# Decoder block on one core: GpSimd's dequantization and second key remainder kept until the last MLP norm is made, the last query block moved ahead, x handled first at the beginning

## The chip, the cores and the metric

The kernel runs on one core of one Trainium2 chip. The metric is the time of one launch in microseconds on the device. Five engines work side by side, each through its own queue of instructions in the order in which they are written: TensorE (`nc.tensor`, PE in the profile), VectorE (`nc.vector`, DVE), ScalarE (`nc.scalar`, ACT), GpSimd (`nc.gpsimd`, POOL) and SyncE (SP, which here only issues transfers). They meet only at semaphores: `.then_inc(s, 1)` raises one when an instruction is done, `wait_ge(s, n)` holds an engine's queue until it has reached n. An engine that waits holds back everything written behind the wait.

## The reference

x is (2, 1024, 256), that is 2048 tokens of 256 numbers, and a context of 77 rows for each of the two batches. Three residual parts follow one another, each ended by a layer norm:

```python
def mixer_block(hidden_states, ...):
    h = rmsnorm(hidden_states, norm_w)
    h = mamba2_mixer(h, ...)        # in_proj, causal conv of 4 taps + silu, softplus(dt), scan, gated rmsnorm, out_proj
    h = hidden_states + h
    residual = h
    h = rmsnorm(h, post_norm_w)
    h = down_w(silu(gate_w(h)) * up_w(h))
    return residual + h

x = _layernorm(x + mixer_block(x, ...))
x = _layernorm(x + cross_attention(x, ctx_1024, ...))   # 16 heads of 16, softmax over 77 keys
x = _layernorm(x + ffn(x, ...))                          # int32 weights / 127, hidden 768
```

## The kernel before

Everything stays on the core: `stream` holds all 2048 tokens as 16 tiles of 128 (partition = token), handled in 4 blocks of 4 tiles. The stages are the projection and convolution of the mixer (four blocks, 0 to 107 us), the scan (16 steps, a step for each tile), the MLP (four blocks), the attention (a loop over 16 tiles, software-pipelined over three of them) and the FFN (four blocks). The order of the work is written out by hand: each of the five engines has one function, and the order of its calls is its queue.

Most products are made in three parts. A float matrix is split into a "high" part, rounded to the fast matmul type, and a "low" part, the remainder; ScalarE makes the high part, VectorE or GpSimd subtracts to get the low one, and TensorE runs high x high, high x low and low x high (`split_product`, line 1518). So every input of a projection passes through three engines: TensorE transposes it into PSUM, ScalarE copies the high part out, VectorE subtracts.

Names that the change touches:

- At the beginning `square_x(0)` (line 780) has ScalarE square the first four tiles of x with a running sum, `rms_x` (553) has GpSimd turn the sums into 1/rms, `norm_first_x` (1093) has VectorE scale the tiles into `hs`, and `transpose_input(0)` (1600) has TensorE transpose them. `split_input_high` (806) and `split_low` (1125) split the result into `x_high` and `x_low`, which lie in the region `parts`. Meanwhile `split_win_high` (788, ScalarE) and `split_win_low` (1084, VectorE) split the projection's weights `win` in six pieces: the B and C columns for both halves k of the depth, then the X columns, then the Z columns. `fill_conv` (1561) runs the convolution's projection.
- Ahead of the scan GpSimd computes softplus and the log decay step by step (618); when it has signalled `log_decay_ready`, TensorE computes the decay sums (`edges`, 1655).
- Between the MLP and the attention, `down_sums` and `down_norm` (1305, 1319, VectorE) add the residual to the last block of the MLP and normalize it. Each block of queries is transposed (`transpose_query`, 1774), split (`drain_query` on ScalarE, `query_low` on VectorE), projected (`queries`, 1793), and given its bias: `add_bias` (1007, ScalarE) writes the high part into `q_pairs`, `add_bias_low` (1389, VectorE) the remainder. Blocks 0 to 2 are done ahead of the attention loop. Block 3, the last to be normalized, is transposed and drained in the loop's tile 0 and projected in its tile 1.
- GpSimd's queue at that place is `keys_remainder(0)`, the rstd of the last MLP block, `keys_remainder(1)` (747), and then the dequantization of the FFN's integer weights, three multiplications of 128x1536 (line 760).
- In the loop `score` (1408) has VectorE take the maximum over the keys and subtract it, for one half of the heads at a time; `exponentials` (1042) is ScalarE's.

## Time and profile before

| | us |
|---|---|
| median of 3 runs | 577.4 (575.68 to 579.3) |
| profiled execution | 574.48 |
| its span, first to last instruction | 572.8 |
| TensorE busy | 510.1 (89%) |
| VectorE busy | 391.4 (68%) |
| ScalarE busy | 271.5 (47%) |
| GpSimd busy | 239.3 (42%) |
| mean granted TensorE clock | 0.965 of full |

Busy times are shares of the span in which an instruction of the engine is running. Matmuls are pipelined, so a busy TensorE is not one at its peak; the chain of work that ended last, and the waits on it, say more than the shares.

### The profile page before, as it was taken

What the parts mean: (1) busy time and instruction counts of PE and PEld (TensorE: products, weight loads), DVE (VectorE), ACT (ScalarE), POOL (GpSimd) and SP (SyncE); (2) the same over time, 40 slices, a digit from 0 to 9 for tenths busy, and PEclk for the clock granted to TensorE, in tenths of its full rate; (3) what the DMA queues carried; (4) which work ended last, traced back from release to release, by engine and by line L of the source; (5) the groups of instructions that cost most, each with busy time, mean ns of one, the idle gap of its engine ahead of it and who ended that gap; (6) DMA issues with size and microseconds to landing.
All of it is one profiled execution on the core that took longest, in us unless ns stands there. A gap on an engine that the chain in (4) does not pass through costs nothing.

```text
span 572.8 us, 8960 instructions
## 1 busy us (share of the span) xinstructions
PE 510.1 (89%) x3140; PEld 434.4 (76%) x3140; DVE 391.4 (68%) x672; ACT 271.5 (47%) x533; POOL 239.3 (42%) x233
## 2 busy tenths in 40 slices
PE   1988899599999996899999993799999989999994
PEld 1877788466777775689889882699899868888884
DVE  2738865677999999756854778777897454646333
ACT  5786467634444446653431662556655342314140
POOL 1442022899998885434341452000520033334151
PEclk9998999699999998899999996899999999999998
DMA  8100320200000003300000000000000000101011
GB/s 313 41 2 2 35 34 2 101 1 1 0 0 0 0 0 106 151 0 1 2 1 1 1 0 1 0 2 2 1 2 1 1 0 2 38 1 38 1 37 37
DMA packets 12172, 13.70 MB, mean 24 GB/s; under 512 B 5482, under 2 KB 10346, under 8 KB 11882
## 3 DMA queue, kind: packets, MB, share of 16 engines
q1 hardware_dynamic: 12138, 13.25, 7.4%
q8 instruction: 21, 0.34, 0.2%
q14 instruction: 13, 0.11, 0.1%
HBM read 10.35 MB, written 2.26 MB: 22 GB/s over the span
## 4 chain that ended last, share of the span: by engine, by line
PE 70%; DVE 13%; ACT 5%; POOL 5%; issue 4%; DMA 1%; DVEq 0%; POOLq 0%; SPq 0%; ACTq 0%
PE psum L1513 50%; PE psum L1833 6%; PE psum L1708 4%; PE psum L1820 3%; DVE stream L1325 2%; DVE q_pairs L1395 2%; DVE work L1238 2%; PE psum L1554 1%; DMA wide<-in_win 1%; POOL work L670 1%; PE psum L1722 1%; ACT psum L925 1%; PE psum L1596 1%; POOL act_low L724 1%; DVE hT_low L1129 1%
## 5 line engine op out<-in xcount | busy, mean ns | idle before, releaser
L724 POOL TENSOR_TENSOR act_low<-late,act_high 128x512 fp32r<-128x512 f32 x44 | 57.0, 1295 | 71.0 <-ACT act_high L970 71.0
L962 ACT ACTIVATE late<-psum 128x512 f32<-128x512 f32 (+1 forms) x48 | 28.6, 597 | 81.4 <-PE psum L1513 81.2
L1339 DVE TENSOR_TENSOR late<-late,psum 128x512 f32<-128x512 f32 x44 | 30.0, 685 | 42.5 <-PE psum L1513 39.8
L1154 DVE SCALAR_TENSOR_TENSOR work<-psum,vec,work 128x509 f32<-128x509 f32 (+2 forms) x72 | 48.3, 739 | 0.0
L538 POOL TENSOR_SCALAR block_in_rstd<-cross_mean_var 128x4 f32<-128x4 f32 x4 | 0.8, 194 | 107.0 <-DVE cross_mean_var L1454 106.8
L970 ACT CAST act_high<-late 128x512 fp32r<-128x512 f32 (+1 forms) x48 | 29.5, 615 | 31.3 <-PE psum L1513 23.8
L1046 ACT ACTIVATE prob<-prob 128x616 f32<-128x616 f32 x32 | 23.0, 718 | 42.0 <-DVE prob L1420 42.0
L1708 PEld LDWEIGHTS psum<-work 128*128 128x128 f32 x256 | 29.8, 191 | 14.7 <-DVE work L1238 12.8
L1310 DVE TENSOR_TENSOR late<-psum,stream 128x256 f32<-128x256 f32 x32 | 13.4, 423 | 40.0 <-PE psum L1513 33.3
L1833 PEld LDWEIGHTS psum<-values,probT 128*128 128x128 f32 (+1 forms) x320 | 36.9, 191 | 3.6 <-ACT probT L1039 3.5
L1513 PE MATMUL psum<-work 128*128 128x512 f32 (+2 forms) x86 | 37.0, 532 | 2.9 <-ACT work L923 2.1
L1833 PE MATMUL psum<-values,probT 128*128 128x51 f32 (+2 forms) x320 | 38.6, 277 | 0.5 <-ACT probT L1039 0.5
L1513 PE MATMUL psum<-hT_high,ffn_gu_high 128*128 128x512 f32 x96 | 37.8, 394 | 0.5 <-DVE stream L1444 0.5
L1513 PE MATMUL psum<-hT_high,mlp_gu_high 128*128 128x512 f32 x88 | 35.8, 407 | 2.4 <-DVE hT_low L1129 1.9
L1513 PE MATMUL psum<-hT_high,ffn_gu_low 128*128 128x512 f32 x96 | 37.5, 390 | 0.0
L1513 PE MATMUL psum<-hT_low,ffn_gu_high 128*128 128x512 f32 x96 | 37.4, 390 | 0.0
L654 POOL TENSOR_SCALAR_AFFINE_SELECT parts<-work 128x2048 fp32r<-128x2048 f32 x16 | 35.9, 2243 | 2.1
L1513 PE MATMUL psum<-hT_high,mlp_gu_low 128*128 128x512 f32 x88 | 35.2, 400 | 0.0
L1513 PE MATMUL psum<-hT_low,mlp_gu_high 128*128 128x512 f32 x88 | 35.2, 400 | 0.0
L1708 PE MATMUL psum<-work 128*128 128x64 f32 x256 | 31.6, 277 | 2.4 <-issue 0.9
L1416 DVE TENSOR_REDUCE late<-psum 128x8 f32<-128x616 f32 x32 | 25.4, 794 | 9.9 <-PE psum L1513 9.7
L908 ACT COPY mixed<-psum 128x256 f32 (+1 forms) x16 | 6.0, 374 | 49.0 <-PE psum L1513 49.0
(218 smaller groups left out, 1594.4 us busy)
## 6 DMA issues: line engine op xcount, KB each, us to landing
stream<-in_x SPq DMA_DIRECT2D x4, 512.0 KB, 7.8
out<-late SPq DMA_DIRECT2D x4, 512.0 KB, 2.9
ffn_gu<-in_ffn_gu SPq DMA_DIRECT2D x1, 1536.0 KB, 8.5
mlp_gu<-in_mlp_gu SPq DMA_DIRECT2D x1, 1408.0 KB, 5.9
wide<-in_win SPq DMA_DIRECT2D x1, 768.0 KB, 5.7
mlp_down<-in_mlp_down SPq DMA_DIRECT2D x1, 768.0 KB, 4.2
ffn_down<-in_ffn_down SPq DMA_DIRECT2D x1, 768.0 KB, 9.8
keys<-keys SPq DMA_DIRECT2D x4, 154.0 KB
```

Of the source, the lines that this page charges most:

```text
L654: nc.gpsimd.affine_select(out=a_upper.rearrange("p a h t -> p (a h) t"), in_=per_head(a_step.rearrange("p a h -> p (a h)"), P), compare_op ...
L724: nc.gpsimd.tensor_tensor(act_low[:, m, :], act[:, m % 2, :], act_high[:, m, :].bitcast(f32), ALU.subtract).then_inc(p.act_ready, 1)
L962: nc.scalar.activation(silu_gate[0:rows, m % 2, :], bank(2 + 2 * (m % 2))[0:rows], ACT.Silu) \
L970: nc.scalar.copy(act_high[0:rows, m, :], act[0:rows, m % 2, :]).then_inc(p.act_high_ready, 1)
L1046: nc.scalar.activation(prob[:, n % 2, heads, :], prob[:, n % 2, heads, :], ACT.Exp, scale=float(HD) ** -0.5) \
L1154: nc.vector.scalar_tensor_tensor(conv[:, m + u, shift:], psum[:, at + 512 * u:at + 512 * u + BLOCK - shift], conv_w[:, conv_place[m + u], ...
L1339: nc.vector.tensor_tensor(act[:, m % 2, :], silu_gate[:, m % 2, :], bank(3 + 2 * (m % 2)), ALU.mult) \
L1416: nc.vector.tensor_reduce(top, scores, AX.X, ALU.max).then_inc(max_ready, 1)
L1513: last = nc.tensor.matmul(out, lhsT, rhs, start=k == 0, stop=k == len(pairs) - 1)
L1708: last = nc.tensor.matmul(bank(4)[:, h * HEAD_DIM:(h + 1) * HEAD_DIM], decay[:, h, :], xdt[:, h, :], start=True, stop=True)
L1820: last = nc.tensor.transpose(bank(4 + f % 2)[0:rows, k * P:(k + 1) * P], flat[:, begin:begin + rows], ident)
L1833: last = nc.tensor.matmul(bank(6)[:, at:at + count * VW], probT[0:rows, j, :], values[b][0:rows, j, 0:count, :].rearrange("p h e -> p (h e)"),
```

## The change

Four edits:

1. GpSimd waits for `mlp.normed` to reach 16, that is for the last normalization of the MLP's last block, before `keys_remainder(1)` and all that follows it.
2. The last query block is transposed, split and drained between blocks 1 and 2 instead of in tile 0 of the attention loop; it is projected behind the first scores of tile 0, and gets its bias in tile 0 instead of in tile 1.
3. At the beginning ScalarE squares tiles 0 and 1 and VectorE tiles 2 and 3 (a product and a sum); VectorE normalizes x ahead of the remainders of the weights; ScalarE splits only the B and C columns before it drains x and the X columns after it.
4. TensorE gets a function `keep_warm`, matmuls on ones whose result nobody reads: seven ahead of the first transposes, two behind them, five ahead of the decay sums of the scan. They write to banks 7 and 0, which nobody uses then.

```diff
@@ gpsimd
             keys_remainder(0)
             out_rstd(mlp, BLOCKS - 1)
+            pool.wait_ge(mlp.normed, TILES)
             keys_remainder(1)
@@ scalar
-            square_x(0)
+            act_e.wait_ge(x_loaded[0], 16)
+            for t in range(BLOCK_TILES // 2):
+                nc.scalar.activation(hs[:, t, :], stream[:, t, :], ACT.Square, accum_out=x_ss[:, t:t + 1])                     .then_inc(x_squared, 1)
             act_e.wait_ge(vec_loaded, 16)
             act_e.wait_ge(win_conv_loaded, 16)
-            split_win_high(WIN_SPLITS[0:2 * KD])
+            split_win_high(WIN_SPLITS[0:KD])
...
             split_input_high(0)
+            split_win_high(WIN_SPLITS[KD:2 * KD])
             act_e.wait_ge(win_z_loaded, 16)
...
             drain_query(2)
-            add_bias(1), add_bias(2)
+            add_bias(1)
+            drain_query(BLOCKS - 1)
+            add_bias(2)
...
                 if n < TILES:
-                    exponentials(n, 0)
                     if n == 0:
-                        drain_query(BLOCKS - 1)
-                    if n == 1:
                         add_bias(BLOCKS - 1)
-                    exponentials(n, 1)
+                    exponentials(n, 0), exponentials(n, 1)
@@ vector
+            last_tiles = slice(BLOCK_TILES // 2, BLOCK_TILES)
+            dve.wait_ge(x_loaded[0], 16)
+            nc.vector.tensor_tensor(hs[:, last_tiles, :], stream[:, last_tiles, :], stream[:, last_tiles, :],
+                                    ALU.mult).then_inc(x_normed, 1)
+            dve.wait_ge(x_normed, 1)
+            nc.vector.tensor_reduce(x_ss[:, last_tiles], hs[:, last_tiles, :], AX.X, ALU.add)                 .then_inc(x_squared, 2)
+            norm_first_x()
             dve.wait_ge(vec_loaded, 16)
             dve.wait_ge(win_conv_loaded, 16)
             split_win_low(range(KD))
-            norm_first_x()
...
             down_norm(mlp, BLOCKS - 1, to_stream)
-            add_bias_low(1), add_bias_low(2)
+            add_bias_low(1)
+            query_low(BLOCKS - 1)
+            add_bias_low(2)
...
                 if n == 0:
-                    query_low(BLOCKS - 1)
-                if n == 1:
                     add_bias_low(BLOCKS - 1)
@@ tensor
+            def keep_warm(k, count):
+
+                spare = v_sb[0].rearrange("p h e -> p (h e)")
+                for _ in range(count):
+                    nc.tensor.matmul(bank(k, DIM), spare[:, 0:P], spare[:, 0:DIM], start=True, stop=True)
+
+            pe.wait_ge(memory_set, 2)
+            keep_warm(7, 7)
             transpose_input(0)
+            keep_warm(7, 2)
...
+            pe.wait_ge(z_drained, TILES)
+            keep_warm(0, 5)
             pe.wait_ge(log_decay_ready, 1)
...
-            queries(1), queries(2)
+            queries(1)
+            pe.wait_ge(mlp.summed, TILES)
+            transpose_query(BLOCKS - 1)
+            queries(2)
...
                 if n == 0:
-                    pe.wait_ge(mlp.summed, TILES)
-                    transpose_query(BLOCKS - 1)
-                if n == 1:
                     queries(BLOCKS - 1)
```

How the queues change at the three places that matter. First ScalarE at the start of the program, before (`act`: a table load, the squares of x, then pieces of the weights `win_high` and the high part of x in `parts`):

```order
L785 ACT_TABLE_LOAD
L785 ACTIVATE work,x_ss<-stream 128x256 x4
L791 ACTIVATE win_high<-wide,vec 128x256 x2
L791 ACTIVATE win_high<-wide,vec 128x512 x2
L812 CAST parts<-psum 128x512 x2
L791 ACTIVATE win_high<-wide,vec 128x520 x2
```

and after:

```order
L797 ACT_TABLE_LOAD
L797 ACTIVATE hs,x_ss<-stream 128x256 x2
L792 ACTIVATE win_high<-wide,vec 128x256 x2
L815 CAST parts<-psum 128x512 x2
L792 ACTIVATE win_high<-wide,vec 128x512 x2
L792 ACTIVATE win_high<-wide,vec 128x520 x2
```

Two squares are gone, and the two pieces of 512 columns moved behind the high part of x. VectorE at the same place, before (`win_low` is the weights' remainder, `hs` the normalized x, `parts` the remainder of its transpose):

```order
L1089 SCALAR_TENSOR_TENSOR win_low<-wide,vec,win_high 128x256 x2
L1097 TENSOR_SCALAR hs<-stream,x_rstd 128x256 x4
L1129 TENSOR_TENSOR parts<-psum,parts 128x512 x2
L1089 SCALAR_TENSOR_TENSOR win_low<-wide,vec,win_high 128x512 x2
L1089 SCALAR_TENSOR_TENSOR win_low<-wide,vec,win_high 128x520 x2
```

and after:

```order
L1124 TENSOR_TENSOR hs<-stream 128x512
L1127 TENSOR_REDUCE x_ss<-hs 128x2
L1100 TENSOR_SCALAR hs<-stream,x_rstd 128x256 x4
L1092 SCALAR_TENSOR_TENSOR win_low<-wide,vec,win_high 128x256 x2
L1138 TENSOR_TENSOR parts<-psum,parts 128x512 x2
```

The product and sum of two tiles are new at the head, and the normalization stands ahead of the weights' remainders. Third, VectorE between the MLP and the attention, before (`stream` the normalization of the last MLP block, `q_pairs` the bias remainders, four for each block, `hT_low` the split of a query block, `late` and `prob` the scores):

```order
L1129 TENSOR_TENSOR hT_low<-psum,hT_high 128x512 x2
L1325 TENSOR_SCALAR stream<-late,block_mean_var,block_rstd 128x256 x4
L1395 SCALAR_TENSOR_TENSOR q_pairs<-psum,vec,q_pairs 64x512 x8
L1416 TENSOR_REDUCE late<-psum 128x8
L1420 TENSOR_TENSOR prob<-psum,late 128x616
L1129 TENSOR_TENSOR hT_low<-psum,hT_high 128x512 x2
L1416 TENSOR_REDUCE late<-psum 128x8
L1420 TENSOR_TENSOR prob<-psum,late 128x616
L1416 TENSOR_REDUCE late<-psum 128x8
L1420 TENSOR_TENSOR prob<-psum,late 128x616
L1395 SCALAR_TENSOR_TENSOR q_pairs<-psum,vec,q_pairs 64x512 x4
```

and after:

```order
L1138 TENSOR_TENSOR hT_low<-psum,hT_high 128x512 x2
L1334 TENSOR_SCALAR stream<-late,block_mean_var,block_rstd 128x256 x4
L1404 SCALAR_TENSOR_TENSOR q_pairs<-psum,vec,q_pairs 64x512 x4
L1138 TENSOR_TENSOR hT_low<-psum,hT_high 128x512 x2
L1404 SCALAR_TENSOR_TENSOR q_pairs<-psum,vec,q_pairs 64x512 x4
L1427 TENSOR_REDUCE late<-psum 128x8
L1431 TENSOR_TENSOR prob<-psum,late 128x616
L1404 SCALAR_TENSOR_TENSOR q_pairs<-psum,vec,q_pairs 64x512 x4
```

The split of block 3 moved from behind the first score to between the bias remainders of blocks 1 and 2, and the bias remainders of block 3 from behind the third score to behind the first. GpSimd's row of instructions is the same in both.

## Rows read from the trace of the kernel before

**Rows 1.** The page's part 4: shares of the chain that ended last, by engine.

```profile
PE 70%; DVE 13%; ACT 5%; POOL 5%; issue 4%; DMA 1%; DVEq 0%; POOLq 0%; SPq 0%; ACTq 0%
```

**Rows 2.** The chain in order of time, 339 to 367: start us, us, what.

```profile
339.33 7.37 DVE stream L1325 x4
...
346.73 0.74 DVE q_pairs L1395
...
352.98 0.81 DVE late L1416
...
356.01 1.30 DVE hT_low L1129 x2
...
357.35 5.37 PE psum L1513 x12
...
365.86 0.81 DVE prob L1420
```

**Rows 3.** Timeline, 6 to 24: start, us, engine, line, what [idle before <-releaser].

```profile
6.93 1.02 POOL L542 TENSOR_TENSOR x_rstd<-x_rstd,half_power 128x4 f32<-128x4 f32 x1
...
8.11 2.13 ACT L791 ACTIVATE win_high<-wide,vec 128x256 fp32r<-128x256 f32 x4 [1.63 <-DMA wide<-in_win]
...
10.05 1.94 PE L1607 MATMUL psum<-con,hs 128*128 128x128 f32 x8 [10.05 <-DVE hs L1097]
11.82 1.07 ACT L812 CAST parts<-psum 128x512 fp32r<-128x512 f32 x2 [1.58 <-PE psum L1607]
...
13.85 1.22 PE L1513 MATMUL psum<-parts,win_high 128*128 128x512 f32 x2 [1.85 <-DVE parts L1129]
...
18.67 0.78 ACT L820 ACTIVATE work<-psum,vec 128x512 f32<-128x512 f32 x1 [1.07 <-PE psum L1513]
...
22.91 0.78 ACT L820 ACTIVATE work<-psum,vec 128x512 f32<-128x512 f32 x1 [0.62 <-PE psum L1513]
```

**Rows 4.** Timeline of POOL: folding of wout, second keys, dequantization, next rstd.

```profile
19.79 1.86 POOL L588 TENSOR_SCALAR wide<-wide,vec 128x256 f32<-128x256 f32 x4
...
339.26 2.86 POOL L750 TENSOR_TENSOR keys_low<-keys,keys_high 128x1232 fp32r<-128x1232 f32 x1
342.07 3.01 POOL L760 TENSOR_SCALAR ffn_gu<-ffn_gu 128x1536 f32<-128x1536 int32 x2
345.05 1.50 POOL L760 TENSOR_SCALAR ffn_down<-ffn_down 128x1536 f32<-128x1536 int32 x1
407.63 0.19 POOL L538 TENSOR_SCALAR block_in_rstd<-cross_mean_var 128x4 f32<-128x4 f32 x1 [61.08 <-DVE cross_mean_var L1454]
```

**Rows 5.** Timeline of DVE at the kernel's end: the last block's normalization.

```profile
568.04 1.38 DVE L1325 TENSOR_SCALAR late<-late,block_mean_var,block_rstd 128x256 f32<-128x256 f32 x4 [1.41 <-POOL block_rstd L542]
```

**Rows 6.** Line 1154, the convolution's taps: duration ns min/median/max, first and last start.

```profile
L1154 DVE SCALAR_TENSOR_TENSOR work<-psum,vec,work x72: 730/740/744, 19.6 to 107.9; 128x509 f32<-128x509 f32 x24, 128x510 f32<-128x510 f32 x24, 128x511 f32<-128x511 f32 x24
```

**Rows 7.** Timelines of ACT and PE between the MLP and the attention.

```profile
338.82 5.65 ACT L1012 ACTIVATE q_pairs<-psum,vec 64x512 fp32r<-64x512 f32 x8 [0.71 <-PE psum L1513]
...
342.59 0.39 PE L1513 MATMUL psum<-hT_high,wq_low 128*128 128x512 f32 x1
...
353.00 0.62 PE L1513 MATMUL psum<-keys_high,q_pairs 128*128 128x308 f32 x1 [5.14 <-DVE q_pairs L1395]
```

**Rows 8.** Two windows: us, busy of PE, PEld, DVE, ACT, POOL; granted clock; DMA.

```profile
353.00:362.20 9.20, 7.64 (x19) 5.83 (x20) 6.35 (x9) 4.27 (x7) 0.00 (x0) 0.50 0.01 2
...
369.00:405.00 36.00, 35.97 (x296) 34.51 (x296) 28.68 (x52) 21.38 (x40) 0.00 (x0) 1.00 0.00 1
```

**Rows 9.** Groups by line: PE's plain f32 matmuls of 256 columns.

```profile
L1513 PE MATMUL psum<-work 128*77 128x256 f32 x8 | 1.9, 379 | 0.0
```

**Rows 10.** Timelines of PE and POOL ahead of the scan.

```profile
102.53 1.77 PE L1554 MATMUL psum<-con,work 128*128 128x128 f32 x8 [2.12 <-ACT work L843]
107.32 1.65 PE L1655 MATMUL psum<-work,con 128*128 128x128 f32 x6 [3.02 <-POOL hs L641]
...
112.45 0.20 POOL L652 COPY work<-hs 128x16 f32<-128x16 f32 x1 [0.92 <-PE psum L1513]
```

More of the change, by code:

```diff
@@ L1604, in transpose_input @@
                     for t in range(BLOCK_TILES):
-                        pe.wait_ge(x_normed, t + 1)
+                        pe.wait_ge(x_normed, t + 2)
                         for k in range(KD):
```

## The prediction

> **What bounds the kernel now.** The page's chain of work that ended last is 70% TensorE, 13% VectorE and 5% each of ScalarE and GpSimd [rows 1]. What can be won without less matmul work is therefore the time in which TensorE waits, and the chain in order of time shows two such places that the change touches. The larger lies between the MLP and the attention. Once the last block's rstd is there, four VectorE normalizations take 7.37 us from 339.33, eight bias remainders take until 352.98, then come the first score, the remainder of the last query block (356.01), and its projection on TensorE, 5.37 us for 12 matmuls [rows 2]. The other is the beginning: no matmul of the convolution starts before 13.85, and ScalarE and VectorE spend 8 to 13.8 on two things in turn, weights and x [rows 3].
>
> **POOL's work kept back.** The four normalizations (128x256, f32, SBUF to SBUF) run from 339.33 to 346.69. GpSimd runs the second keys' remainder and the three dequantizations from 339.26 to 346.55, back to back [rows 4]. Each of the four seems held until a GpSimd instruction ends. The same four instructions at the kernel's end, with GpSimd idle, take 1.38 us [rows 5]. With the wait on `mlp.normed` GpSimd starts only after the fourth, so this term is 7.37 - 1.38 = 6.0 us, all of it on the chain.
>
> What the wait queues: behind it on GpSimd stand `keys_remainder(1)` (2.86 us), three dequantizations (3.01 and 1.50) and `ffn_in_rstd(0)`. They shift from 339.3-346.6 to about 340.8-348.1. Their readers come tens of us later: `keys_high/low` of batch 1 at query tile 8 of 16, the dequantized weights at tile 6, and GpSimd did nothing more until 407.6 in the trace of before [rows 4]. So the delay costs nothing; the cover would have to shrink by over 30 us before it did.
>
> The 7.3 us of GpSimd now lie beside other VectorE work: the bias remainders of block 1, the split of block 3 and the bias remainders of block 2. All of these read one operand from PSUM. No row shows them beside GpSimd. The nearest is the convolution's instruction (one operand PSUM, one SBUF, like the bias remainder): 72 of them, the first of them beside GpSimd's folding of wout from 19.79 and most alone, took 730 to 744 ns [rows 4, 6]. I take zero; the other end is that each is held as the normalizations were, 6.0 us lost again. The Trainium skill ("SBUF — State Buffer", Who interferes with whom) says that a VectorE instruction with at most one SBUF input, outside the two-port modes, does not contend with GpSimd; by it the price is zero too, and the x*x product at the beginning, which has two SBUF inputs, would be the exposed one, but GpSimd's memsets are over by then.
>
> **Last query block moved ahead.** Before, VectorE needs the score of tile 0 (352.98) first, then waits for ScalarE to drain block 3, and TensorE, idle for 5.1 us before 353.0, projects it at half clock: 0.50 granted from 353.0 to 362.2, the lower of its two levels, 1.2 GHz [rows 2, 7, 8]. After, I lay the queues out from the traced durations. Normalized at 340.7; TensorE has finished `queries(1)` at 340.0 and waits 0.7 us, transposes block 3 in 0.9 (340.8-341.7), then does `queries(2)` in 2.8 (341.7-344.5; half of the 5.37 that such a projection took at half clock, and the last of the 24 matmuls of blocks 1 and 2 started at 342.59 in before). ScalarE finishes the four bias drains of block 1 at 341.65 (8 in 5.65 us from 338.82) [rows 7], drains block 3 until 342.75, and block 2's bias until 345.9. VectorE: bias remainders of block 1 340.7-343.8 (4 at 0.78), split of block 3 343.8-345.1 (1.30), remainders of block 2 345.1-348.2, score of tile 0 348.2-349.85. `queries(3)` follows on TensorE at 345.1-347.9, with the clock still up. Then remainders of block 3 until 352.95, and three more half scores of 1.63 us until 357.85. In before the matching end, of the fourth half score, is 366.67 [rows 2]. The whole stretch is 366.67 - 357.85 = 8.8 us shorter, of which 6.0 is the term above and 2.8 the move. The Exp table load, hidden behind the bias remainders in before, now follows the bias drains of block 3 (349.4-350.7); it delays the first exponential by 1 us but not the second, which VectorE sets.
>
> The wait added here stands in TensorE's queue: `queries(2)` and the first scores stand behind the transposes of block 3, about 1.6 us later than before. VectorE, which needs them, is busy until 345.1, so nothing is lost.
>
> Against this: after `queries(3)` TensorE has little to do from 350.5 to 354.6, and the gap of 5.1 us in before ended at half clock [rows 7, 8]. At half clock the first one or two attention steps would cost up to 2.5 us; at full clock none. I take 1.2, so this region gives 7.6 us (6.3 to 8.8).
>
> **The beginning.** VectorE squares two of the four tiles and ScalarE the other two (ScalarE took four in turn, and the rstd was done at 7.95); the normalization of x no longer stands behind the weight remainders (TensorE could start on its first tile at 10.05, 2.1 us after the rstd); ScalarE splits only the B and C columns (the two 256-wide of the four from 8.11, estimate 0.9 us) before it drains x [rows 3]. Estimate: rstd between 7.1 (half of the squares' time gone) and 7.95 (nothing gained), the four normalizations up to 1.4 us more (as in [rows 5]), the last transposes behind them by 0.4 at full clock and by up to 1.1 at half (1.94 us for the eight in before). ScalarE's own splits last until 9.0, so it drains x from 9.0 to 9.8 instead of 11.82; VectorE's remainder and the first convolution matmul follow as before, 2.0 us later: 11.0 to 11.8 instead of 13.85.
>
> What is late next is ScalarE: X and Z columns, the four squares of block 1, the bias taps and a table load are still in turn. Its idle times before 11.82, 18.67 and 22.91 were 1.58, 1.07 and 0.62, all waits for TensorE [rows 3]. They sum to 3.3, about the most the stage can give; the least, from the 11.8, is 2.0. I take 3.0. From 24 to 340 us the same instructions wait on each other in the same way, and I find nothing there that holds on to an absolute time.
>
> The seven warming matmuls ahead of the transposes: a plain f32 one of 256 columns is two records, 8 records took 1.9 us, so 0.48 us each at full clock and 0.95 at half [rows 9]: 3.3 to 6.7 us from about 1.2. They end by 7.9 at the worst, when the first tile is ready at 7.5 at the earliest; price 0 to 0.4. Their yield is that the convolution need not start at half clock (its first two took 1.22 us, 0.61 each [rows 3]), but with ScalarE behind it, that time is already inside the 3.0.
>
> **Five warming matmuls ahead of the mixer.** TensorE reaches them after the tokens of block 3 (102.53, at half clock: 1.77 us for eight) and is otherwise idle until 107.32. They take 2.4 to 4.8 us from 104.3, so at half clock they overrun the wait by up to 1.8 us. What follows at half clock (edges, tokens, decay, 5.1 us) becomes about 2.5 shorter. But GpSimd sat idle only 0.92 us for it at 112.45 [rows 10] and is the slower neighbour in the scan. Worth 0 to 0.9; I take 0.3.
>
> **Sum.** 7.6 + 3.0 + 0.3 = 10.9 us. The profiled execution took 574.48 us (span 572.8, and 1.7 around it), so 563.6 us on its own base; the median shown is 577.4, 2.9 above it, which gives 566.5. I predict 566.
>
> **Rivals.** (a) GpSimd's work keeps costing: the bias remainders are held like the normalizations, or the normalizations are slow for another reason. Then the 6.0 comes back, and 4.9 is left: 572.5. For it speaks that no row shows these forms together; against it the 72 even durations. (b) The head start of 3.0 is given back at a later wait, or the clock falls in another gap of the projection stage: 7.9 is left, 569.5. (c) The clock. From 369 to 405 TensorE is busy for 35.97 of 36 us at the full clock [rows 8], so a stretch of the attention at half clock takes up to twice as long and loses half its length. If the quiet spot at 350.5 sends the engine to half clock and it stays there, 22 us use up all of the 10.9; from there on the kernel is slower, at 60 us by 30 - 10.9 = 19, 596. What the rows show against it: in before the engine was at half clock from 353.0 and back by 362.2, with 12 matmuls in an unbroken row from 357.35 [rows 2, 8]. The Trainium skill ("TensorE: Matmul & The Clock Gate", The HAM clock gate) puts the ramp's penalty under 1% of a typical span; by that the loss here would stay below 5.7 us, an estimate from that page, and the kernel faster still.
>
> **How the numbers follow.** The forecast has 0.74, (a) 0.10, (b) 0.12, (c) 0.04. The forecast alone spans about 562.5 to 568.5 (region ends 6.3 and 8.8, beginning 2.0 to 3.3, mixer 0 to 0.9, and 1 us of base to either side). The range takes in (b) and leaves out (a) and (c): 561.5 to 571. A measurement of this kernel tells about 1%, 5.8 us, from no change. Faster by more than that are the forecast and (b), 0.86; within it (a), 0.10; slower (c), 0.04.
>
> **What would show it.** Four normalizations of about 1.4 us together with GpSimd's keys remainder starting behind them; bias remainders still at 0.75 each beside GpSimd; block 3's projection of about 2.8 us at full clock ahead of tile 0's scores; the first convolution matmul near 11; the mixer's first steps unchanged within a microsecond. The forecast is wrong if the bias remainders lengthen, if the granted clock stays at half after the first attention steps, or if the 3 us of the beginning are gone by the time the MLP starts.

## The result and the profile after

The changed kernel takes 562.28 us (median of 4 runs, 561.99 to 563.97) beside 576.72 us for the kernel before (4 runs, 575.68 to 579.3): a ratio of 0.9748, with an interval of 0.9719 to 0.9777. It is faster, by 14.4 us on the medians. The prediction was 566.0, with 561.5 to 571.0 as its range. The profiled executions, one of each, are 562.29 (span 560.6) and 574.48 (span 572.8), 12.2 us apart. The sum of the prediction, 10.9, was made against the second. Of all the executions below one counts as slow, the slowest of the kernel with the beginning alone (578.52): it stands in that kernel's list and in no ratio or fit.

GpSimd marks the stages with its rstd instructions. Three of them in the kernel before, then the same in the changed kernel (start, us, engine, line, what):

```profile
36.30 0.19 POOL L538 TENSOR_SCALAR x_rstd<-x_ss 128x4 f32<-128x4 f32 x1 [13.54 <-ACT work L785]
...
338.00 0.19 POOL L538 TENSOR_SCALAR block_rstd<-block_mean_var 128x4 f32<-128x4 f32 x1 [3.60 <-DVE block_mean_var L1303]
...
465.11 0.20 POOL L538 TENSOR_SCALAR block_in_rstd<-cross_mean_var 128x4 f32<-128x4 f32 x1 [45.72 <-DVE cross_mean_var L1454]
```

```profile
32.69 0.19 POOL L538 TENSOR_SCALAR x_rstd<-x_ss 128x4 f32<-128x4 f32 x1 [11.47 <-ACT work L786]
...
333.03 0.19 POOL L538 TENSOR_SCALAR block_rstd<-block_mean_var 128x4 f32<-128x4 f32 x1 [3.60 <-DVE block_mean_var L1312]
...
393.86 0.19 POOL L538 TENSOR_SCALAR block_in_rstd<-cross_mean_var 128x4 f32<-128x4 f32 x1 [50.84 <-DVE cross_mean_var L1465]
...
452.88 0.20 POOL L538 TENSOR_SCALAR block_in_rstd<-cross_mean_var 128x4 f32<-128x4 f32 x1 [47.27 <-DVE cross_mean_var L1465]
```

The changed kernel is ahead by 3.61 us at the first mark, 4.97 at the second, 13.77 at 393.86 (407.63 in [rows 4]) and 12.23 at the last, and it ends with that. So 3.6 came from the beginning, 8.8 from the stretch between MLP and attention; 1.4 was gained on the way to 333 and 1.5 given back between 394 and 453.

The chain of the changed kernel through the MLP's end, in order of time (start us, us, what), beside [rows 2]:

```profile
334.35 1.38 DVE stream L1334 x4
...
335.76 0.75 DVE q_pairs L1404
...
338.89 1.29 DVE hT_low L1138 x2
...
343.34 0.81 DVE late L1427
...
349.82 1.41 PE psum L1522 x4
...
352.09 0.81 DVE prob L1431
```

The four normalizations take 1.38 us in place of 7.37. The fourth half score starts at 352.09; in before it was at 365.86, 13.8 later. GpSimd's instructions stand behind the fourth normalization now, beside the bias remainders (compare [rows 4]):

```profile
335.81 2.85 POOL L750 TENSOR_TENSOR keys_low<-keys,keys_high 128x1232 fp32r<-128x1232 f32 x1 [1.50 <-DVE stream L1334]
338.62 2.95 POOL L761 TENSOR_SCALAR ffn_gu<-ffn_gu 128x1536 f32<-128x1536 int32 x2
341.53 1.49 POOL L761 TENSOR_SCALAR ffn_down<-ffn_down 128x1536 f32<-128x1536 int32 x1
```

The durations (ns, min/median/max) of all 16 bias remainders, of which eight now lie beside GpSimd, show none that was held:

```profile
L1404 DVE SCALAR_TENSOR_TENSOR q_pairs<-psum,vec,q_pairs x16: 743/750/757, 323.6 to 347.3; 64x512 fp32r<-64x512 f32 x16
```

TensorE there, beside [rows 7]: block 3's transposes, its projection's first and last matmul, and the score behind the quiet spot.

```profile
335.83 1.07 PE L1742 MATMUL psum<-con,stream 128*128 128x128 f32 x8 [0.62 <-issue]
...
340.24 0.50 PE L1522 MATMUL psum<-hT_high,wq_high 128*128 128x512 f32 x1
...
342.90 0.40 PE L1522 MATMUL psum<-hT_high,wq_low 128*128 128x512 f32 x1
...
349.82 0.63 PE L1522 MATMUL psum<-keys_high,q_pairs 128*128 128x308 f32 x1 [3.97 <-DVE prob L1431]
```

The projection runs at full clock, 340.24 to 343.30, and not at half as in before. The beginning, beside [rows 3]:

```profile
6.22 1.01 POOL L542 TENSOR_TENSOR x_rstd<-x_rstd,half_power 128x4 f32<-128x4 f32 x1
...
7.77 1.14 PE L1616 MATMUL psum<-con,hs 128*128 128x128 f32 x8 [0.95 <-DVE hs L1100]
...
8.25 0.91 ACT L792 ACTIVATE win_high<-wide,vec 128x256 fp32r<-128x256 f32 x2 [3.06 <-DMA wide<-in_win]
...
9.06 1.05 ACT L815 CAST parts<-psum 128x512 fp32r<-128x512 f32 x2
...
11.07 0.73 PE L1522 MATMUL psum<-parts,win_high 128*128 128x512 f32 x2 [1.30 <-DVE parts L1138]
```

The first convolution matmul comes at 11.07 in place of 13.85. ScalarE waits 3.06 us for the input weights, which the DMA brings at 8.25: that is now ScalarE's longest wait in the beginning.

### The profile page after: what moved, and what is told of

Same layout as the page of the kernel before. It is cut to its first block, busy times and chain, and to the rows that moved or that the text cites. A ratio compares the mean times of both kernels' runs of the same rounds, so it can differ in the third digit from the quotient of the medians.

```text
span 560.6 us, 9016 instructions
## 1 busy us (share of the span) xinstructions
PE 515.8 (92%) x3168; PEld 438.8 (78%) x3168; DVE 389.0 (69%) x674; ACT 270.0 (48%) x529; POOL 237.3 (42%) x233
## 4 chain that ended last, share of the span: by engine, by line
PE 71%; DVE 12%; ACT 8%; issue 4%; POOL 2%; DMA 1%; ACTq 0%; DVEq 0%; SPq 0%; POOLq 0%
PE psum L1522 51%; PE psum L1856 6%; PE psum L1728 5%; PE psum L1843 3%; DVE work L1163 2%; DVE q_pairs L1404 2%; DVE work L1247 2%; PE psum L1563 1%; DVE stream L1334 1%; ACT psum L929 1%; DMA wide<-in_win 1%; PE psum L1742 1%; ACT work L786 1%; POOL act_low L724 1%; DVE late L1427 1%
## 5 line engine op out<-in xcount | busy, mean ns | idle before, releaser
L1427 DVE TENSOR_REDUCE late<-psum 128x8 f32<-128x616 f32 x32 | 25.4, 794 | 10.9 <-PE psum L1522 10.8
```

The costliest lines, as they stand in the source:

```text
L1427: nc.vector.tensor_reduce(top, scores, AX.X, ALU.max).then_inc(max_ready, 1)
```

## The experiments

**Each edit alone.** Three kernels take the kernel before and one edit each.

```diff
             out_rstd(mlp, BLOCKS - 1)
+            pool.wait_ge(mlp.normed, TILES)
             keys_remainder(1)
```

> The kernel before with GpSimd's new wait alone. Theory (the prediction's first term): the four normalizations fall from 7.37 us to about 1.4 and everything behind them comes 6.0 us earlier, so about 571 us beside 577 (ratio 0.990, 0.988 to 0.993 if the third-block query projection still runs at half clock behind them). Rival 1: the bias remainders, now beside GpSimd's dequantization, slow down by what the normalizations gained, ratio 0.998 to 1.000. Rival 2: the gain of the whole change comes from the clock and not from these four instructions; then the normalizations shorten, but the first score matmul moves less than 3 us.

Measured 570.03 us (4 runs, 566.92 to 572.32), ratio 0.9891, 0.9828 to 0.9953.

```diff
-            add_bias_low(1), add_bias_low(2)
+            add_bias_low(1)
+            query_low(BLOCKS - 1)
+            add_bias_low(2)
...
-                if n == 0:
-                    query_low(BLOCKS - 1)
```

(and the same on ScalarE and TensorE)

> The kernel before with the last query block's move alone (transposes, drain and remainder ahead of the third block's bias), GpSimd as before. Theory (second term): 2.8 us earlier, since VectorE no longer waits for the fourth block's projection between the first two tokens tiles' scores: about 574 us, ratio 0.995. Rival: while the normalizations are held by GpSimd until the same time, the transposes that need them cannot run any earlier, and VectorE has the same work left behind them: under 1 us, ratio 0.998 to 1.001. If the projection also leaves the stretch of half clock, up to 4.5 us, ratio 0.992.

Measured 572.1 us (10 runs, 570.24 to 574.93), ratio 0.9937, 0.9907 to 0.9966.

```diff
-            square_x(0)
+            for t in range(BLOCK_TILES // 2):
+                nc.scalar.activation(hs[:, t, :], stream[:, t, :], ACT.Square, accum_out=x_ss[:, t:t + 1])
...
+            keep_warm(7, 7)
             transpose_input(0)
+            keep_warm(7, 2)
```

> The kernel before with the beginning's edits alone (x squared on two engines, its norm first, warming matmuls before and behind the first transposes), nothing in the mixer or later. Theory (third term): the first convolution matmul at about 11 us in place of 13.85, 3.6 us by the first gating, and no more: 573.5 us, ratio 0.994. Rival: the clock's half-speed stretches lie at other instructions when everything comes 3.6 us earlier, each of them worth up to 1.7 us where TensorE is the bound; then the gain at the end differs from the 3.6 us at 24 us by 1.5 or more in one direction or the other, and the granted clock of the stretches from 36 to 52 us and from 440 to 460 us shows where.

Measured 574.74 us (10 runs, 568.88 to 578.52), ratio 0.9954, 0.9915 to 0.9992. Its profiled execution was the slowest of the ten, at a mean clock of 0.946; only its beginning is read here, where the third block's rstd comes at 32.39.

Against the 576.98 of the kernel before, measured beside them, these are gains of 7.0, 4.9 and 2.2. But the executions of one kernel lie 7 us and more apart, so the readings below decide.

**One edit taken away.** Two kernels take the changed kernel without the wait, and without the block's move.

```diff
-            pool.wait_ge(mlp.normed, TILES)
             keys_remainder(1)
```

> The changed kernel without GpSimd's new wait. Theory: the four normalizations stand beside GpSimd's work again, 7.3 us in place of 1.38, and the stretch from the last MLP block's variance to the first block's cross attention, 60.8 us in three traces of the changed kernel and its variants, grows by 6: about 67 us, and the time to 568 (at an equal granted clock). Rival: with the fourth query block moved, VectorE has other work to put ahead and loses under 3 us.

Measured 570.2 us (7 runs, 568.22 to 572.06), ratio to before 0.9902, 0.9867 to 0.9937. The normalizations and GpSimd in its profile:

```profile
335.30 7.29 DVE L1333 TENSOR_SCALAR stream<-late,block_mean_var,block_rstd 128x256 f32<-128x256 f32 x4 [0.24 <-POOL block_rstd L542]
```

```profile
335.23 2.80 POOL L750 TENSOR_TENSOR keys_low<-keys,keys_high 128x1232 fp32r<-128x1232 f32 x1
```

```diff
-            query_low(BLOCKS - 1)
             add_bias_low(2)
...
+                if n == 0:
+                    query_low(BLOCKS - 1)
```

> The changed kernel without the last query block's move. Theory: 2.8 us more at an equal granted clock, 565, with VectorE waiting over 1 us for the fourth block's transposes and their remainder between the first scores, and more (up to 5) where that projection falls into a stretch of half clock. Rival: once the normalizations are quick the transposes are early enough anyway, and under 1 us is lost.

Measured 566.89 us (4 runs, 565.94 to 568.23), ratio to before 0.9828, 0.9778 to 0.9877. The projection, between the scores again, waits and runs at half clock:

```profile
347.68 0.80 PE L1523 MATMUL psum<-hT_high,wq_high 128*128 128x512 f32 x1 [1.65 <-DVE hT_low L1139]
```

The cleanest reading is the stretch itself, from the last MLP block's rstd to the first of the attention. In the windows below the columns are us; busy time of PE, PEld, DVE, ACT and POOL; granted clock; DMA. In turn: before, the wait alone, the move alone; then the changed kernel without the wait, without the move, and whole.

```profile
338.00:407.63 69.63, 56.39 (x391) 50.87 (x390) 57.32 (x91) 38.88 (x68) 8.46 (x7) 0.90 0.00 1
```

```profile
338.07:405.01 66.94, 59.63 (x391) 54.29 (x390) 51.38 (x91) 39.06 (x68) 8.37 (x6) 0.87 0.00 1
```

```profile
338.94:406.63 67.69, 56.48 (x391) 51.94 (x390) 57.34 (x91) 39.08 (x68) 8.38 (x6) 0.90 0.00 1
```

```profile
333.98:401.54 67.56, 56.34 (x391) 51.85 (x390) 57.34 (x91) 39.09 (x68) 8.38 (x7) 0.90 0.00 1
```

```profile
334.33:398.05 63.72, 56.23 (x391) 51.08 (x390) 51.31 (x91) 38.87 (x68) 8.38 (x6) 0.92 0.00 1
```

```profile
333.03:393.86 60.83, 54.84 (x391) 49.80 (x390) 51.36 (x91) 38.99 (x68) 8.41 (x7) 0.94 0.00 1
```

VectorE's busy time tells the first edit: 57.3 without the wait, 51.3 to 51.4 with it, 5.9 to 6.0 us each time. The lengths tell the rest. Taken away from the whole change, the wait is worth 67.56 - 60.83 = 6.7 us and the move 63.72 - 60.83 = 2.9; added alone, without the wait, the move is worth 69.63 - 67.69 = 1.9. The wait alone and the changed kernel without the move have the same code in this stretch, yet they take 66.94 and 63.72: the first one's TensorE has a lower granted clock there, 0.87 beside 0.92, and 3.4 us more busy time for the same 391 matmuls. So the wait alone did bring its 6.0 us, with the first score matmul at 347.09 in place of 353.00, and lost half of it again to the clock in this execution. Both rivals of the wait alone fall: its eight bias remainders took 6.23 us, and the score moved by 5.9. The move's rival (under 1 us) and that of the change without the wait (under 3 us) fall too.

**The kernel before, a second time.**

> The kernel before, unchanged, for a second profile. Theory: where the clock falls is not fixed by the program: the same instructions run at half clock in one execution and at full clock in another, so this profile has its half-speed stretches at other places than the first (48 to 52, 103 to 113, 225 to 237, 348 to 362 us), and its time differs from 574.5 by about 0.33 us for each thousandth of the mean granted clock. Rival: they lie at the same instructions within 1 us, and the time follows something else.

578.53 us, span 576.8, mean granted clock 0.954; the first profile has 574.48 and 0.965. Four windows, in the first profile and then in the second, and the stretch of the second:

```profile
39.00:43.00 4.00, 4.00 (x27) 3.63 (x28) 0.00 (x0) 3.32 (x7) 3.77 (x6) 1.00 0.00 0
48.00:52.00 4.00, 4.00 (x20) 3.73 (x19) 3.81 (x7) 1.84 (x6) 0.00 (x0) 0.57 0.00 0
346.00:362.50 16.50, 9.00 (x28) 6.97 (x29) 13.34 (x18) 4.48 (x7) 0.55 (x1) 0.59 0.00 1
369.50:377.50 8.00, 8.00 (x70) 7.80 (x70) 6.56 (x12) 4.59 (x8) 0.00 (x0) 1.00 0.00 0
```

```profile
39.00:43.00 4.00, 3.53 (x18) 3.53 (x19) 0.00 (x0) 3.23 (x6) 3.84 (x5) 0.57 0.00 0
48.00:52.00 4.00, 3.96 (x27) 3.48 (x28) 4.00 (x8) 3.33 (x7) 1.13 (x1) 1.00 0.00 0
346.00:362.50 16.50, 9.66 (x32) 7.43 (x32) 13.32 (x19) 4.78 (x8) 0.32 (x1) 0.59 0.00 1
369.50:377.50 8.00, 8.00 (x43) 7.96 (x43) 4.61 (x9) 3.69 (x7) 0.00 (x0) 0.57 0.00 0
...
337.79:410.24 72.45, 59.30 (x391) 54.00 (x390) 57.37 (x91) 39.08 (x68) 8.45 (x7) 0.86 0.00 1
```

The theory of this run holds in part. Where TensorE works almost without a break (39 to 43, 48 to 52, 369.5 to 377.5) the half clock lies at other instructions with nothing changed, and this time the way from MLP to attention took 72.45 us in place of 69.63. But behind TensorE's long wait ahead of the attention the clock is low at the same place in both profiles, 0.59 from 346 to 362.5: there the first half of the rival is right. The theory's price holds only roughly: 0.011 less clock would be 3.6 us, and the measured difference is 4.05.

That gives a way to compare kernels whose executions differ. The 102 executions of the ten kernels without further fillers are fitted with one constant for each kernel and one common slope on the mean granted clock. The slope is 0.31 us (0.26 to 0.35) for each thousandth. The constants, as differences from the kernel before at an equal clock (95%, about):

| kernel | executions | mean clock | at equal clock, us |
|---|---|---|---|
| before | 50 | 0.957 | 0 |
| wait alone | 4 | 0.964 | -4.6 ± 1.3 |
| query block alone | 10 | 0.962 | -2.7 ± 0.8 |
| beginning alone | 9 | 0.954 | -3.7 ± 0.9 |
| changed, no wait | 7 | 0.962 | -4.5 ± 1.0 |
| changed, no query move | 4 | 0.963 | -7.6 ± 1.2 |
| changed, no warming at all | 4 | 0.964 | -8.7 ± 1.3 |
| changed, none in the mixer | 4 | 0.966 | -10.7 ± 1.3 |
| changed | 4 | 0.970 | -10.0 ± 1.3 |
| changed, two remainders moved | 6 | 0.968 | -9.8 ± 1.1 |

The edits alone add up to 11.0, the whole has 10.0, the prediction's sum was 10.9. The beginning alone has the 3.6 of its theory, and the spread of its executions is what its rival spoke of. Most of what is left of the 14.4 goes with the clock: the means, 0.0121 apart, are 3.7 us by the slope. A good part of that is no luck but the change itself. Between MLP and attention the four traces with both edits of that place have a clock of 0.94 to 0.97, the seven others without fillers there 0.84 to 0.92. In the changed kernel it is 0.94, before 0.90 and 0.86; weighted by the lengths, 3.6 us of clock are missing there now, and 7.0 and 10.1 were missing before. Over a span of 570 us that alone is 0.006 to 0.011 of the mean. So the 10.0 at an equal clock leaves out a part of what the change does.

**Warming matmuls taken away.**

```diff
-            pe.wait_ge(memory_set, 2)
-            keep_warm(7, 7)
             transpose_input(0)
-            keep_warm(7, 2)
...
-            pe.wait_ge(z_drained, TILES)
-            keep_warm(0, 5)
```

> The changed kernel without any of its warming matmuls (the nine small groups at the beginning and the five in the mixer). Theory: the first transposes and the first two convolution steps run at half clock again, about 1.3 us lost by 13 us (transposes 1.94 in place of 1.14, first convolution matmuls 1.22 in place of 0.73), and the mixer's scan as before within 0.5: about 563.5 us, ratio to the kernel before 0.977. Rival: the warming matmuls carry most of the beginning's 3.6 us because a warm TensorE stays ahead afterwards; then 565 us or more. Other rival: nothing is lost by the end, 562.3, because the scan and the stretches of half clock give and take as much as that.

Measured 565.71 us (4 runs, 564.64 to 566.52), ratio 0.9827, 0.978 to 0.9874. In its profile the transposes and the first convolution matmuls are at half clock, the latter come 0.5 us later than in the changed kernel, and the third block's rstd, 32.69 there, 1.9 us later:

```profile
7.80 1.94 PE L1616 MATMUL psum<-con,hs 128*128 128x128 f32 x8 [7.80 <-DVE hs L1100]
...
11.59 1.22 PE L1522 MATMUL psum<-parts,win_high 128*128 128x512 f32 x2 [1.85 <-DVE parts L1138]
...
34.57 0.19 POOL L538 TENSOR_SCALAR x_rstd<-x_ss 128x4 f32<-128x4 f32 x1 [12.85 <-ACT work L786]
```

The weights land at the same time in both (8.23 and 8.25), and ScalarE waits for TensorE again: 0.42, 0.86 and 0.61 us. So about half of the beginning's 3.6 us hangs on the warming, more than the theory's 1.3, and the time is the rival's (565 or more). By the end of the MLP it is 3.9 us behind. Whether the second 2.0 belong to the warming stays open: they are lost in the first steps of the scan, where the kernel below, without the mixer's five alone, loses nothing. Over all executions it is 3.4 us behind by the medians, and 1.3 ± 1.7 at an equal clock.

> The changed kernel without the mixer's five warming matmuls. Theory (the prediction's 0.3 us): the scan's first step begins up to 1 us later and the scan takes that back, so the end differs by under 0.5 us, 562 to 563 us. Rival: the scan keeps it, 563.3 or more.

Measured 562.56 us (4 runs, 561.62 to 564.83), ratio 0.9769, 0.9719 to 0.9819: no difference from 562.28. In the changed kernel the five ran for the most part at half clock (0.51 from 98 to 101.5; 3.57 us for ten records from 98.93), and the 0.2 us that the scan's second step gained were gone at its third.

**Fillers in front of TensorE's waits.** Two kernels put such matmuls ahead of further waits, in the changed kernel and in the one before (in the latter also those of the change itself, and other ones at the attention's entry).

```diff
+                if f == 0 and i in WARM_TOKENS:
+                    need(pe, t_drained, 5 * i - 1)
+                    keep_warm(4, WARM_TOKENS[i])
                 pe.wait_ge(silu_done, CONV_TILES * i + m + 1)
...
             transpose_block(mlp.hs_ready, mlp.hT_split, mlp.hT_filled, 0)
+            keep_warm(4, 4)
...
+                if n == 1:
+                    keep_warm(6, 7)
```

> The changed kernel with warming matmuls in front of nine more of TensorE's waits (two waits for ScalarE in the convolution, the scan's first step, the scan's end, the MLP's first product, the second score, the last attention steps), each shorter than the wait it fills. Theory: the clock decides the difference between executions and about 1.5 us per half-speed stretch where TensorE is the bound; with the quiet places filled the stretches near 98, 112, 221, 228 and 443 us go, which is 3 to 6 us: 556 to 559 us, ratio to the kernel before 0.965 to 0.970, with a smaller spread. Rival: the fillers stand in the way or the clock falls all the same, and the time is 561 to 565.

Measured 566.46 us (6 runs, 563.81 to 570.53), ratio 0.9831, 0.9784 to 0.9879. The theory falls, and the time lies above the rival's 561 to 565 too. The mean clock did rise, to 0.977 to 0.991, but the time rose with it by 4 us. The profiled execution is the slowest of the six, 8.2 us behind the changed kernel's; 3.9 of these are lost by the third block's rstd, 1.4 of them because the input weights landed late, at 9.63. Two later places show a cost that does not hang on this execution. At the MLP's start GpSimd's `mlp_down_low` began 2.45 us behind the start of VectorE's four foldings in the changed kernel, when they had just ended; in the filled one it began 1.45 us behind it, and the two collided. VectorE, GpSimd, and TensorE's wait in the filled kernel:

```profile
226.58 5.63 DVE L1295 SCALAR_TENSOR_TENSOR mlp_gu_low<-mlp_gu,vec,mlp_gu_high 128x512 fp32r<-128x512 f32 x4
```

```profile
228.03 3.76 POOL L719 TENSOR_TENSOR mlp_down_low<-mlp_down,mlp_down_high 128x1536 fp32r<-128x1536 f32 x1 [0.39 <-ACT mlp_down_high L992]
```

```profile
233.46 0.80 PE L1522 MATMUL psum<-hT_high,mlp_gu_high 128*128 128x512 f32 x1 [3.83 <-DVE hT_low L1138]
```

In the changed kernel the same four instructions of VectorE took 2.46 us and TensorE waited 1.91. From the start of VectorE's foldings (two more stand ahead of the four) to the first product of the MLP it is 6.7 us there and 9.4 in each of the three filled kernels: 2.7 us. And at the attention's entry the fillers ran and the clock fell all the same, a little later:

```profile
352.00:361.50 9.50, 6.49 (x38) 5.33 (x38) 7.96 (x12) 4.70 (x8) 0.00 (x0) 1.00 0.00 0
361.50:368.50 7.00, 7.00 (x34) 6.85 (x33) 2.90 (x5) 2.69 (x5) 0.00 (x0) 0.51 0.01 2
```

```profile
339.58:403.56 63.98, 59.40 (x405) 53.82 (x404) 51.22 (x91) 39.09 (x68) 8.38 (x6) 0.95 0.00 1
```

Now the low clock lies where TensorE is busy for 7.00 of 7.00 us, and VectorE waits 2.53 and 1.88 us for it; in the changed kernel it lies from 346 to 354.5, behind the quiet spot, where it costs nothing (see below). So the stretch from MLP to attention takes 63.98 us, and 64.00 in the third filled kernel, in place of 60.83, though its mean clock is no lower (0.95 beside 0.94).

> The kernel before with the same fillers, those of the change's beginning and mixer too, and in the attention's entry three groups where its own waits stand; nothing else of the change. Theory: its stretches at half clock go as well, so it gains 5 to 9 us on the kernel before (568 to 572) and its spread shrinks; the changed kernel with fillers then stands 11 to 12 us below it: 6.0 by the normalizations, 2.8 by the query block, 2 to 3 by the beginning. Rival: the change gained by the clock more than by its work, and with fillers in both the distance is under 8 us.

Measured 578.88 us (12 runs, 575.17 to 582.22), ratio 1.005, 1.0017 to 1.0083: no gain either, where the theory had 5 to 9 us, and the spread did not shrink. The distance between the two filled kernels is 12.4 us by the medians, near the 11 to 12 of the theory; but their fillers at the attention's entry differ, so it is no clean measure of the change.

> The changed kernel with fillers, and GpSimd's remainders of the query and output weights moved from the second MLP block, where its four normalizations took 5.27 us, to the end of the third, where VectorE reads PSUM. Theory: those four normalizations come down to 3.3 us as in the blocks behind, and the block's period from 25.1 to 24.2 us: 0.9 us below the filled kernel without the move. Rival: TensorE paces this block and nothing changes (within 0.3), or the products from PSUM slow down beside GpSimd and the third block is the longer one.

Measured 566.71 us (6 runs, 565.66 to 567.6), ratio 0.9846, 0.9807 to 0.9884, the same as the filled kernel without the move, where the theory had 0.9 us less. The second MLP block's period is 24.2 us in place of 25.1, as expected, but the end doesn't tell it.

**The move without fillers.**

```diff
-                if i == 1:
-                    remainder(wq_high_ready, wq_low_ready, wq_low, wq, wq_high)
-                    remainder(wo_high_ready, wo_low_ready, wo_low, wo, wo_high)
                 for m in range(2, MLP_FULL):
                     mlp_remainder(i, m)
+                if i == 2:
+                    remainder(wq_high_ready, wq_low_ready, wq_low, wq, wq_high)
+                    remainder(wo_high_ready, wo_low_ready, wo_low, wo, wo_high)
```

> The changed kernel, and GpSimd's remainders of the query and output weights from the second MLP block to the end of the third; no fillers. Theory: 0.9 us less as between the two filled kernels, about 561.4, and below both kernels. Rival: it is lost among the stretches of half clock (ratio to the changed kernel's time within 0.2%).

Measured 563.28 us (6 runs, 561.33 to 565.02), ratio 0.9772, 0.9732 to 0.9813, so the rival holds as far as the time tells. In the profile the four normalizations take 3.31 us from 265.20, where the changed kernel has 5.27, and the period is 24.2 again. No kernel of these is shown to beat the changed one.

## Why the prediction held, and where it missed

**POOL's work kept back** (6.0 predicted). Right: 1.38 us with the wait and 7.29 without it in the changed kernel, and 5.9 to 6.0 of VectorE's busy time in three pairs of traces. The fit at an equal clock gives somewhat less, 4.6 ± 1.3 for the wait alone and 5.5 ± 1.5 for the wait taken away. The disputed part, zero for the bias remainders beside GpSimd, was right as well: 743 to 757 ns. The rule that was named for it (the Trainium skill, "SBUF — State Buffer", Who interferes with whom) agrees with this case in both directions: operations with one operand from PSUM went on undisturbed, and the folding with two SBUF inputs took 5.63 us in place of 2.46 beside GpSimd.

**The query block** (2.8 predicted). Right: 2.9 by the stretch, on top of the wait as the sum has it, and 2.4 to 2.7 at an equal clock. The queue laid out by hand gave 8.8 for both terms together, and 8.8 it is (69.63 to 60.83).

**The allowance of 1.2 for half clock behind the quiet spot.** This missed: it cost nothing. The clock did fall there:

```profile
346.00:354.50 8.50, 4.23 (x17) 3.85 (x18) 7.20 (x10) 3.75 (x7) 0.00 (x0) 0.60 0.00 0
```

But VectorE is busy for 7.2 of these 8.5 us and sets the end. Three more kernels with both edits have the same length within 0.04 us, one of them at a granted clock of 0.97 there, where this one has 0.94. So the region gave 8.8, the upper end, and rival (c) did not come.

**The beginning** (3.0 predicted). 3.6 at the third block's rstd (4.1 against the second profile of before, which has it at 36.77), 3.7 ± 0.9 alone: the term was too small, and above its upper end of 3.3. The mechanism held: from 8.25, when it has the weights, until 22.73 ScalarE does not wait for TensorE once in the changed kernel. But before it waited four times in that work, and the prediction added up only three, 1.58, 1.07 and 0.62. The one that it left out:

```profile
16.82 0.78 ACT L820 ACTIVATE work<-psum,vec 128x512 f32<-128x512 f32 x1 [0.36 <-PE psum L1513]
```

All four are 3.63. That these waits go hangs on the clock, though: without the warming matmuls three come back, and the lead at the third block's rstd is 36.30 - 34.57 = 1.7. And ScalarE's row starts when the DMA has brought the weights, at 8.11 in before and 8.25 now. In the profile of the kernel without the mixer's five they came 1.36 us later, and all the beginning with them:

```profile
9.61 0.51 ACT L792 ACTIVATE win_high<-wide,vec 128x256 fp32r<-128x256 f32 x1 [4.37 <-DMA wide<-in_win]
```

Three of the fourteen traces have them at 9.6, one of these with the old beginning; the others at 7.7 to 8.4.

**The mixer's five** (0.3). None can be measured (-0.7 ± 1.7 for the kernel without them).

**"Nothing there that holds on to an absolute time".** This step failed as far as it says that the lead is carried on unchanged. By the fourth block's normalization (52.09 us in before, 46.82 now) the lead had grown from 3.61 to 5.27, since before had TensorE at half clock from 48 to 52 and the changed kernel did not have it there. From the third block's normalization to the fourth this one profile takes 14.4 us, the thirteen other traces, the second one of before among them, 12.7 to 12.8. By 453 the lead had lost 1.54, since it has half clock where before had none:

```profile
442.50:446.50 4.00, 4.00 (x12) 3.16 (x12) 0.68 (x2) 0.00 (x0) 0.00 (x0) 0.57 0.00 0
```

In the kernel with the two remainders moved, the same window is at 1.00; and the two profiles of before take 57.48 and 59.05 us for this way, the changed kernel 59.02. These are stretches that move from one execution to the next with nothing changed. In this pair of traces they nearly cancel, which is luck, and why 8.8 and 3.6 make 12.2.

**The base.** Here lies most of the distance to the time. The prediction took the profiled 574.48, saw the median 2.9 above it, and carried these 2.9 over as a constant, to 566.5. They were no constant. The profiled execution had one of the higher clocks of its kernel (0.965, where 50 executions average 0.957), and in an ordinary one the stretch that the change shortens is longer too, 72.45 us. The changed kernel's median is its profile's time, 562.28 and 562.29, and the prediction's figure on the profile's own base, 563.6, was the better one.

## What to carry to other kernels

Look for GpSimd work beside VectorE instructions whose inputs all come from SBUF, and put it beside those that read PSUM: in this kernel that was 6 us for one wait. Before laying a gain on a base, see how far the executions of the kernel lie apart and whether the granted clock orders them; compare variants at an equal clock, or by the length of one stretch with its granted clock beside it. Work that shifts against another engine's can land on a collision that it had missed: the fillers cost 2.7 us that way. And a low clock costs only where TensorE sets the end, so a filler that moves it there loses time.

## What the runs showed of the hardware

50 executions of the kernel before took 572.68 to 579.89 us, and their mean granted clock, 0.947 to 0.968, goes with the time (correlation -0.85). The Trainium skill ("TensorE: Matmul & The Clock Gate", The HAM clock gate) says that the gate's timing doesn't start anew with a kernel and that runs of one kernel vary by it; the two profiles of the kernel before agree. The penalty of under 1% that it gives for the ramp is not all that the gate takes here: the executions alone lie 1.3% apart. Behind TensorE's quiet spot ahead of the attention all eleven traces without fillers there show a low clock, 0.66 or less over 2.5 us; in rows of almost unbroken work it came and went with nothing changed. What makes TensorE keep its clock through a wait stayed open: matmuls put into the waits raised the mean clock and did not keep it from falling at 361.5.
